# GpSimd computes the power of the next stream ahead of scaling the present one

**Profiler page.** The page is one execution under the profiler, slowest core; times in us unless marked ns, Lnnn a source line. Parts: engine busy times, 40 slices in busy tenths (PEclk is TensorE's granted clock), DMA queues, the critical chain, the costliest instruction groups (busy, mean ns, idle before and its releaser), DMA issues.

```text
span 2481.9 us, 61267 instructions
## 1 busy us (share of the span) xinstructions
PE 2369.7 (95%) x19696; PEld 2308.8 (93%) x19953; DVE 2068.3 (83%) x5803; ACT 1883.0 (76%) x2317; POOL 2019.6 (81%) x1718
## 2 busy tenths in 40 slices
PE   6929999999999999999999999999998999999999
PEld 6819999999999999999999999999988899999999
DVE  6999999999999999999999999996877344444443
ACT  3889999999999999999999999975654333333333
POOL 5869999999999999999999999997667644444444
PEclk9969999999999999999999999999998999999999
DMA  9200000000000000000000000011334555555554
GB/s 251 90 0 1 0 0 0 0 0 0 0 0 0 0 0 0 0 0 0 0 0 0 0 0 0 0 30 38 114 117 147 198 214 211 210 214 212 208 213 151
DMA packets 124232, 162.43 MB, mean 65 GB/s; under 512 B 14638, under 2 KB 77258, under 8 KB 124144
## 3 DMA queue, kind: packets, MB, share of 16 engines
q1 hardware_dynamic: 115056, 144.26, 17.5%
q0 software_dynamic: 9088, 17.14, 2.0%
HBM read 36.35 MB, written 24.58 MB: 25 GB/s over the span
## 4 chain that ended last, share of the span: by engine, by line
DVE 58%; PE 32%; issue 6%; ACT 2%; POOL 1%; DMA 0%; SPq 0%; DVEq 0%; POOLq 0%; ACTq 0%
DVE pair_stats L690 26%; DVE state L775 20%; PE psum L1505 11%; PE psum L1514 11%; DVE state L756 7%; PE psum L1327 4%; PE psum L1317 2%; DVE it_vars L694 2%; PE psum L1478 1%; ACT state L1168 1%; DVE x_stats L690 1%; DVE resid L802 1%; PE psum L1495 1%; DVE state L771 1%; POOL sorted_rows L622 1%
## 5 line engine op out<-in xcount | busy, mean ns | idle before, releaser
L1327 PEld LDWEIGHTS psum<-w_ffn,turned 128*128 128x128 f32 x7680 | 1009.6, 192 | 36.1
L1327 PE MATMUL psum<-w_ffn,turned 128*128 128x128 f32 x7680 | 1013.1, 275 | 12.8 <-issue 0.2
L573 POOL TENSOR_TENSOR it_rstd<-it_vars,minus_half 128x8 f32<-128x8 f32 x480 | 785.7, 1637 | 0.0
L576 POOL TENSOR_TENSOR state<-state,it_rstd 128x768 f32<-128x768 f32 x480 | 708.2, 1475 | 37.6
L690 DVE BATCH_NORM_STATS2 pair_stats<-state 128x6 f32<-128x256 f32 x1920 | 685.3, 418 | 0.0
L1317 PE MATMUL psum<-ident,state 128*128 128x128 f32 x4352 | 594.0, 280 | 54.8 <-DVE state L771 44.4
L775 DVE SCALAR_TENSOR_TENSOR state<-state,psum 128x1024 f32<-128x1024 f32 x464 | 560.6, 1208 | 0.5 <-ACT state L1160 0.3
L1317 PEld LDWEIGHTS psum<-ident,state 128*128 128x128 f32 x4352 | 476.2, 142 | 71.8 <-issue 54.5
L1163 ACT ACTIVATE state<-state 128x1024 f32<-128x1024 f32 x480 | 512.6, 1068 | 29.3 <-DVE state L771 9.1
L1151 ACT COPY turned<-psum 128x1024 f32<-128x1024 f32 x480 | 485.7, 1012 | 56.9 <-PE psum L1317 19.6
L1160 ACT ACTIVATE state<-psum 128x1024 f32<-128x1024 f32 x464 | 481.3, 1037 | 0.0
(11 more groups left out here) (236 smaller groups left out, 1844.0 us busy)
## 6 DMA issues: line engine op xcount, KB each, us to landing
adjT<-resid SPq DMA_DIRECT2D x312, 320.0 KB
resid<-in_x_dram SPq DMA_DIRECT2D x16, 512.0 KB, 7.2
state<-in_adj_dram SPq DMA_DIRECT2D x16, 512.0 KB, 7.2
adjT<-sorted_rows SPq DMA_DIRECT2D x91, 66.5 KB, 1.9
resid<-sorted_rows SPq DMA_DIRECT2D x65, 66.5 KB, 1.9
resid<-in_L_ffn_W_dram SPq DMA_DIRECT2D x16, 256.0 KB
adjT_dram<-adjT SPq DMA_DIRECT2D x7, 512.0 KB, 4.5
adjT<-adjT_dram SPq DMA_DIRECT2D x7, 512.0 KB, 3.5
```

The source lines that it names most:

```text
L573: nc.gpsimd.tensor_tensor(it_rstd[s % 8][:, :], it_vars[s % 4][:, :], minus_half[:, 0:TILES], ALU.pow).then_inc(it_pow, 1)
L576: nc.gpsimd.tensor_tensor(values[s][:, 0:POOL_TILES, :], values[s][:, 0:POOL_TILES, :], wide(it_rstd[s % 8][:, 0:POOL_TILES]), ALU.mult).t ...
L1327: last = nc.tensor.matmul(dst[:, t, :], stationary(t), moving(t), start=bias is None and m == 0, stop=m == len(terms) - 1, skip_group_chec ...
```

**Starting point.**

| what | value |
|---|---|
| median of 3 runs | 2482.62 us (2481.98 to 2483.86) |
| the profiled execution's own time | 2483.75 us |
| its span in the profile | 2481.9 us |
| busy share: PE, PEld, DVE, ACT, POOL | 95%, 93%, 83%, 76%, 81% |
| power on GpSimd (L573), 480 instructions | 785.7 us, 1637 ns each |
| scaling on GpSimd (L576), 480 instructions | 708.2 us, 1475 ns each, 37.6 us idle ahead of them |
| granted TensorE clock from 300 to 1600 us | 1.00 |

**Computes.**

```python
def _L0_ffn_ref(x, ln_w, ln_b, W, b):          # N_ITERS = 30
    def step(h, _):
        h = h + 0.01 * jnp.tanh(h)
        h = h * jax.nn.sigmoid(h)
        h = _layernorm(h, ln_w, ln_b)          # (h - mean) * rsqrt(var + EPS) * ln_w + ln_b
        h = jnp.einsum('bsc,dc->bsd', h, W) + b
        return (h, None)
    x, _ = jax.lax.scan(step, x, None, length=N_ITERS)
    return x

x = x + _L0_ffn_ref(_layernorm(x, axis=-1), L0_ffn_ln_w, L0_ffn_ln_b, L0_ffn_W, L0_ffn_b)
```

**Modification.** The power leaves the body of the stream's slot for a function of its own. GpSimd computes the power of stream 0 ahead of everything, and each slot then computes the power of stream s + 1 before it scales stream s. The last round of 16 slots is taken out of the loop, so that the power after the last stream is left out. Each power still waits for the variance of its own stream, each scaling for its own power; the instructions, their sizes and their number stay. `it_vars` has four buffers and `it_rstd` eight, as before.

```diff
-            def iteration(base):
+            def power(base, s):
+                pool.wait_ge(it_var, base + (s + 1))
+                nc.gpsimd.tensor_tensor(it_rstd[s % 8][:, :], it_vars[s % 4][:, :], minus_half[:, 0:TILES],
+                                        ALU.pow).then_inc(it_pow, 1)
+
+            def iteration(base, end=False):
                 for s in range(STREAMS):
-                    pool.wait_ge(it_var, base + (s + 1))
-                    nc.gpsimd.tensor_tensor(it_rstd[s % 8][:, :], it_vars[s % 4][:, :], minus_half[:, 0:TILES],
-                                            ALU.pow).then_inc(it_pow, 1)
+                    if not end or s + 1 < STREAMS:
+                        power(base, s + 1)
                     pool.wait_ge(it_pow, base + (s + 1))
                     nc.gpsimd.tensor_tensor(values[s][:, 0:POOL_TILES, :], values[s][:, 0:POOL_TILES, :],
                                             wide(it_rstd[s % 8][:, 0:POOL_TILES]), ALU.mult).then_inc(it_scaled, 1)
 
+            power(0, 0)
             iteration(0)
-            with pool.Fori(STREAMS, STEPS, STREAMS) as q:
+            with pool.Fori(STREAMS, STEPS - STREAMS, STREAMS) as q:
                 iteration(q)
+            iteration(STEPS - STREAMS, end=True)
```

**Forecast.** The prediction took GpSimd to set the 3.15 us slot, with TensorE's floor near 3.03 us next. It took 3.045 us a slot, 0.10 us less over 480 slots, 48 us in all: 2434 us, between 2422 and 2456.

**After the run.** Run time went down by 0.56%.

| | before | changed |
|---|---|---|
| median, us | 2481.98 (2480.92 to 2483.86) | 2467.95 (2467.40 to 2469.53) |
| ratio, 95% interval | | 0.9944 (0.9929 to 0.9958) |
| the profiled execution's own time and span, us | 2483.75, 2481.9 | 2468.36, 2466.3 |

The change makes the kernel 14.0 us faster. That is less than a third of the 48 us that were forecast, and outside the range.

A forecast was written before the change was run, and what follows sets the result against it.

The forecast's parts named there:

- GpSimd sets the slot before: Iterations, old order: GpSimd's power and scaling fill a slot of 3.15 us but for one gap of 0.08 us.
- The gap of 0.08 us between a power and the scaling that needs it goes, and an overlap of 0.04 us comes: 3.03 us a slot: GpSimd in the iterations: a slot of 3.03 to 3.07 us, worth 38 to 58 us over 480 slots.
- VectorE is held by GpSimd, not the limit itself: VectorE's two tiles, 0.66 us, include a stall estimated at 0.2 us; without it VectorE needs about 2.95 us a slot.
- TensorE has 0.11 us of slack in a slot, and its floor is near 3.03 us: TensorE in the iterations: product loads of 0.99 and 1.10 us show the slack; TensorE is the next limit.
- All 480 slots are alike: Iterations: one saving, 0.10 us a slot, was applied to all 480 slots, 48 us in all.
- The strongest way to the other side: GpSimd waits in each slot for a younger variance: Iterations: VectorE's late variance costs GpSimd some 0.1 us a slot, about 2530 us; chance of slower 0.04.
- Stages outside the iterations only move forward: Before and after the iterations: the stages shift earlier, with no further gain or loss counted.

**Why the forecast of 2434 us missed the 2467.95 us measured.**

The main cause of the outcome: the new order does what it was expected to do on GpSimd, and two other things take most of it back. Counted from the start of GpSimd's first scaling to that of its last, the order alone is worth 56.9 us (1507.4 us before; 1450.5 us where both other things were taken away). TensorE, which can't go faster than 3.09 us a slot (a slot is one step of one stream; there are 480), takes back 23.8 us. A lock between GpSimd and VectorE in the first round of 16 slots, in which each holds up the other's instructions, takes back 13.0 us. What is left is 20.1 us there, and 14.0 us of the whole time.

- **GpSimd sets the slot before.** Right. With TensorE's bias products left out, the kernel before kept its slot of 3.147 us, and took 2486.60 us beside 2483.76. And the new order on GpSimd took the slot to 3.028 us once nothing else held it.
- **The gap of 0.08 us between a power and the scaling that needs it goes, and an overlap of 0.04 us comes: 3.03 us a slot.** Right. With less TensorE work (no bias products) and the first round's lock taken away, the changed kernel took 2435.49 us, with 3.028 us a slot. With the same TensorE work left out of both, that is 51.1 us less than the old order; the first round's operand was not moved in the old order, which had no such lock.
- **VectorE is held by GpSimd, not the limit itself.** Right: its chain of waits gave way to TensorE's, and its two tiles went from 0.66 to 0.47 us. The old chain of waits had named it for a stall inside an instruction. With both other things taken away the chain names VectorE again, while GpSimd's power and scaling fill the slot of 3.03 us without a gap.
- **TensorE has 0.11 us of slack in a slot, and its floor is near 3.03 us.** This step failed. The floor is 3.09 us and the slack was 0.06; without the bias products the changed kernel's time fell by 19.1 us, to 2448.89. The slack was read from a slot of the kernel before in which TensorE had just waited, and there the transpositions' loads took 0.83 us from their start to the next group (timeline, weight loads):

```profile
1000.24 0.86 PEld L1317 LDWEIGHTS psum<-ident,state 128*128 128x128 f32 x8
1001.07 0.10 PEld L1323 LDWEIGHTS psum<-bias_mv,ones_bf 128*128 128x128 bf16 x1
```

  Back to back, in the changed kernel, they take 0.88, and each set of product loads 1.00 instead of 0.99. The right number stood in the trace of the kernel before, in the last products of the iterations, where TensorE works back to back (timeline, transpositions):

```profile
1671.26 1.04 PE L1317 MATMUL psum<-ident,state 128*128 128x128 f32 x8
...
1674.34 1.04 PE L1317 MATMUL psum<-ident,state 128*128 128x128 f32 x8
...
1677.43 1.04 PE L1317 MATMUL psum<-ident,state 128*128 128x128 f32 x8
```

  They start 3.08 and 3.09 us apart. With 3.09 for 3.045 us the forecast gain of 48 us would have been about 27 us (480 times 0.057 us), and the time about 2455 us; the 13 us from there to 2467.95 come from elsewhere.
- **All 480 slots are alike.** This was taken for granted and failed as well. In the first round VectorE adds the tanh term with both operands in SBUF, and twelve of GpSimd's powers met such an instruction. In the changed kernel, in eleven of these slots, it starts 0.02 us ahead of the power, the power takes 2.76 us for 1.64, and the slot 4.21 us. With one operand in PSUM no power took longer than 1.65 us, and with TensorE out of the way this was worth 13.4 us of the time. The Trainium skill ("SBUF — State Buffer", SBUF: two separate sides) says that a VectorE instruction with two SBUF inputs and a GpSimd instruction that reads SBUF compete for a shared pair of ports, that the one that starts first has the pair for the whole instruction, and that the other blocks. The trace agrees where VectorE starts first. Where the power starts first it does not: in the kernel before such an instruction began 0.32 us into a power of 1.64 us and took its usual 1.21 us. The changed order enters the round with two powers ahead of the first scaling, and the second starts 0.45 us behind that instruction: it took 2.34 us, and 1.64 us from the same start with the operand in PSUM. Why the lock then keeps itself up until the operands change isn't tested.
- **The strongest way to the other side: GpSimd waits in each slot for a younger variance.** It did not happen in the changed kernel, but it is real and was priced too low, at 0.1 us a slot. With the first round's tanh in PSUM, which also gave ScalarE one more wait, GpSimd waited 0.44 us for the variance in every slot from 241 us on, the slot was 3.51 us, 0.36 us more than before, and the kernel took 2652.58 us. In that run GpSimd at 3.03 us a slot gained on a VectorE that followed TensorE's 3.09, until its scaling came ahead of VectorE's two tiles; then those were held, and the variance behind them was late. With less TensorE work the same kernel stayed at 3.04 us. Why the changed kernel doesn't slip there itself isn't tested. Its trace suggests that the power is held there for 0.05 us in each slot (1.69 for 1.64 us) by VectorE's two tiles, which start 0.08 us ahead of it.
- **Stages outside the iterations only move forward.** Right behind TensorE's last product: what follows took 790.1 us before and 790.3 after. But the end of the iterations lost 4.8 us: from the last scaling to the last product it is 31.0 us before and 35.8 after. So of the 20.1 us won on GpSimd 15.9 reach the last product, which starts at 1676.0 for 1691.9 us; the first scaling starts 0.6 us earlier too. The two profiled executions differ by 15.4 us, the medians by 14.0. In that stretch the last two scalings stand back to back (2.90 us together) and VectorE's two tiles take 2.83 us beside them; that this makes up the 4.8 us isn't shown.

GpSimd's first power starts 2.7 us earlier in the changed kernel's profile (149.1 for 151.8 us), ahead of anything that was changed; in the profiles of the other four runs it lies from 150.3 to 151.8 us, so it seems to vary from one execution to the next. What follows the last product took from 790.1 to 797.7 us in the six profiles; why stays open (three of them, without the block's result, work on other data there). So a few microseconds between two whole times need not come from the slots.

**What to carry to other kernels.**

When the engine that sets the pace gets faster, take the next engine's floor from a stretch where that engine works back to back, as in a pipeline's last steps, and not from its instructions in a slot where it waits. Look at the first and last rounds apart from the middle: here a round in which VectorE read both operands from SBUF lost 13 us. And where two engines hold each other's instructions, their order in the slot is a state that can tip: an edit that freed the first round of this lock took the kernel to 2652.58 us, 184.6 us more than the changed kernel.

**What was not expected of the hardware.**

A GpSimd power of eight values to a partition takes 1.64 us, but 2.76 us if a VectorE instruction of 1.21 us with both operands in SBUF starts 0.02 us ahead of it; a VectorE instruction on eight values takes 1.44 us for 0.16 when it starts 0.17 us behind GpSimd's scaling, and took 1.72 us once when it started 0.21 us ahead of it. The same instructions of the two engines run at different paces in one execution: with the first round's tanh in PSUM at 3.03 us a slot up to 236 us, and, once the scaling comes ahead of VectorE's two tiles, at 3.51 us.
